# Third layer's local attention: 256 gathered keys in place of all 1601, batches unrolled four deep

**Trace summary.** The page is one execution under the profiler, slowest core; times in us unless marked ns, Lnnn a source line. Parts: engine busy times, 40 slices in busy tenths (PEclk is TensorE's granted clock), DMA queues, the critical chain, the costliest instruction groups (busy, mean ns, idle before and its releaser), DMA issues. The chain is left out here.

```text
span 3262.2 us, 60779 instructions
## 1 busy us (share of the span) xinstructions
PE 2777.9 (85%) x22767; PEld 1535.5 (47%) x22770; DVE 2369.5 (73%) x3332; ACT 2019.7 (62%) x4011; POOL 694.6 (21%) x599
## 2 busy tenths in 40 slices
PE   1899999994499999998689966759599999999398
PEld 1444444442244444443467744535344444444266
DVE  2788878875588888886566656756588888885587
ACT  1578778874278778787345532225377877877254
POOL 2122222210322222220321112314312222220132
PEclk9899989985599999998799978968789999997599
DMA  5322222200222222220200011100222222220100
GB/s 142 111 82 91 79 76 92 72 12 7 97 75 89 79 85 83 82 72 2 66 13 1 1 45 59 60 30 2 97 72 82 82 82 82 82 72 11 41 1 13
DMA packets 56017, 197.52 MB, mean 61 GB/s; under 512 B 6901, under 2 KB 26237, under 8 KB 55733
## 3 DMA queue, kind: packets, MB, share of 16 engines
q1 hardware_dynamic: 55732, 193.73, 18.2%
HBM read 127.09 MB, written 66.63 MB: 59 GB/s over the span
## 5 line engine op out<-in xcount | busy, mean ns | idle before, releaser
L761 DVE TENSOR_REDUCE L_partmax<-L_guard 128x2 f32<-128x804 f32 x1536 | 1480.4, 994 | 316.8 <-PE L_guard L574 284.5
L715 ACT ACTIVATE L_probs<-L_score 128x512 f32<-128x512 f32 (+1 forms) x2688 | 1364.1, 565 | 395.9 <-PE L_score L589 387.2
L607 PE MATMUL L_o_ps<-L_probs,L_vx 128*32 128x256 f32 (+1 forms) x9984 | 858.1, 418 | 15.9 <-issue 15.6
L589 PE MATMUL L_score<-L_qs,L_kst 32*128 32x256 f32 (+1 forms) x4992 | 778.0, 348 | 15.2 <-ACT L_probs L715 15.2
L574 PE MATMUL L_guard<-L_kst,L_qg 32*128 32x402 f32 x3072 | 694.3, 470 | 55.8 <-DMA L_kst<-key_stacks 41.7
L589 PEld LDWEIGHTS L_score<-L_qs,L_kst 32*128 32x128 f32 (+1 forms) x4992 | 490.9, 191 | 474.8 <-ACT L_probs L715 206.5
L574 PEld LDWEIGHTS L_guard<-L_kst,L_qg 32*128 32x128 f32 x3072 | 293.8, 195 | 194.6 <-DVE L_partmax L761 84.0
L607 PEld LDWEIGHTS L_o_ps<-L_probs,L_vx 128*32 128x32 f32 (+1 forms) x9984 | 205.0, 111 | 236.5 <-issue 137.2
L1459 ACT ACTIVATE e_gated<-e_g_ps 128x512 f32<-128x512 f32 x224 | 133.9, 598 | 262.2 <-PE e_g_ps L1371 261.9
L860 POOL CAST L_tqh<-L_tq 128x256 fp32r<-128x256 f32 x96 | 38.8, 405 | 1184.3 <-ACT L_tq L693 1183.9
L1526 DVE TENSOR_TENSOR e_hid<-e_gated,e_l_ps 128x512 f32<-128x512 f32 x224 | 154.2, 688 | 150.9 <-PE e_l_ps L1371 143.7
(11 more groups left out here) (335 smaller groups left out, 3257.4 us busy)
## 6 DMA issues: line engine op xcount, KB each, us to landing
L_kst<-key_stacks SPq DMA_DIRECT2D x96, 800.5 KB, 4.4
key_stacks<-L_khigh SPq DMA_DIRECT2D x48, 800.5 KB, 6.3
L_ctxT<-in_ctxT SPq DMA_DIRECT2D x24, 800.5 KB, 4.6
key_stacks<-L_klow SPq DMA_DIRECT2D x24, 800.5 KB, 7.5
w_ctxT<-in_ctxT SPq DMA_DIRECT2D x8, 800.5 KB, 6.5
e_w_stage<-in_L_experts SPq DMA_DIRECT2D x8, 768.0 KB, 4.3
w_ctxn<-in_ctx SPq DMA_DIRECT2D x8, 768.0 KB
key_stacks<-ones_line SPq DMA_DIRECT2D x6, 800.5 KB
```

Of the source, the lines that this page charges most:

```text
L589: done = nc.tensor.matmul(ps[0:chunk_rows(c), (c - 2 * i) * S:(c - 2 * i + 1) * S], kst[s % G][rows, keys(c)], qs[s % 2][rows, :], start=T ...
L607: last = nc.tensor.matmul(o_ps[32 * j:32 * j + 32, 0:S], vx[0:rows, g * J + j, c, :], probs[place][0:rows, c % 2, :], start=c == 0, stop=c ...
L715: nc.scalar.activation(probs[unit % PROBS][0:rows, :, :].rearrange("p c q -> p (c q)")[:, 0:wide], score_ps[n % SBANKS][0:rows, 0:wide], A ...
L761: nc.vector.tensor_reduce(partmax[:, q, 2 * half:2 * half + 2, run], bank(n)[:, :].rearrange("p (a w) -> p a w", a=2)[:, :, 0:RUN], axis=A ...
```

**Starting point.**

| | us |
|---|---|
| median of 3 runs | 3295.57 |
| lowest, highest | 3284.21, 3311.19 |
| the profiled execution's own time | 3263.96 |
| its span in the profile | 3262.2 |
| mean granted TensorE clock, as a share of full speed | 0.877 |

**Task.**

```python
# encoder_outputs: ctx_1024 (8, 1601, 128); decoder_h_t: layernorm(x) (8, 256, 128)
# p_t = condB_pt, drawn from 0 to 226.919; src_len from 1201 to 1601
idx = jnp.arange(l, dtype=jnp.float32)                       # l = 1601
attn_start = jnp.maximum(p_t - WINDOW, 0.0)                  # WINDOW = 16
attn_end = jnp.minimum(p_t + WINDOW, src_end)
mask = (idx[None, :] < attn_start[:, None]) | (idx[None, :] > attn_end[:, None])
score = jnp.einsum('nqh,hk,nlk->nql', decoder_h_t, W_a, encoder_outputs)
score = jnp.where(mask[:, None, :], -1000000000.0, score)
align = jax.nn.softmax(score, axis=2)
gauss = jnp.exp(-(idx[None, :] - p_t[:, None]) ** 2 / DEV_POW)   # DEV_POW = 128
align = align * gauss[:, None, :]
context = jnp.einsum('nql,nlh->nqh', align, encoder_outputs)
return jnp.tanh(jnp.concatenate([context, decoder_h_t], axis=2) @ W_c.T)
```

**Modification.**

`local_attention` is rewritten. For each batch a first key is computed on VectorE (the centre less 128, rounded, kept between 0 and 1345), and GpSimd issues two indirect transfers of 128 rows of 512 bytes each, at row numbers that VectorE wrote. These 256 keys are turned by TensorE and multiplied by the mask on VectorE as they leave PSUM. Masks for all batches are made at once. The keys outside the 256 enter the softmax's sum as one term. The Gaussian is a scale of the copy out of PSUM. All buffers in SBUF have one slice per batch, PSUM is used as four pairs of banks, and the loops are unrolled: in round i the engines work on the keys of batch i, scores of i-1, turning of i-2, context of i-3 and output of i-4.

The lines that the diff adds, cut (what it takes out is shown above):

```diff
+    SPAN = 2 * P
+    PLACE_LAG, TURN_LAG, CONTEXT_LAG, OUT_LAG = 1, 2, 3, 4
+    ROUNDS = B + OUT_LAG
...
+        after, valid, below = sb("after", [P, B, SPAN]), sb("valid", [P, B, SPAN]), sb("below", [P, B, SPAN])
+        window = sb("window", [P, B, 2, D])
+        aT = sb("aT", [P, B, S])
...
+        act_ps = [psum(f"act_ps{i}") for i in range(2)]
+        dve_ps = [psum(f"dve_ps{i}") for i in range(2)]
+        score_ps = [psum(f"score_ps{i}") for i in range(2)]
+        turned_ps = [psum(f"turned_ps{i}") for i in range(2)]
...
+        N_IN = 7
+        FIRST_STEPS = 10
+            sp.dma_start(centre[:, :], t["condB_pt"][None, :].to_broadcast([P, B])).then_inc(w_in, 16)
+            sp.dma_start(length_int[:, :], t["_lenS2"][None, :].to_broadcast([P, B])).then_inc(w_in, 16)
+            sp.dma_start(row[:, :], t["key_numbers"]).then_inc(w_in, 16)
+            sp.dma_start(number[:, :], t["numbers"][None, 0:SPAN].to_broadcast([P, SPAN])).then_inc(w_in, 16)
+            sp.dma_start(batch[:, :], t["numbers"][None, 0:B].to_broadcast([P, B])).then_inc(w_in, 16)
...
+            pool.wait_ge(placed, 1)
+            for b in range(B):
+                for half in range(2):
+                    nc.gpsimd.indirect_dma_start(
+                        out=window[:, b, half, :], out_offset=None,
+                        in_=t["ctx_1024"].rearrange("b l d -> (b l) d"),
+                        in_offset=bass.IndirectOffsetOnAxis(ap=place[:, b, half:half + 1], axis=0)).then_inc(window_in[b], 16)
+            for b in range(B):
+                pool.wait_ge(window_in[b], 32)
...
+            nc.vector.memset(floor[:, :], -MASKED).then_inc(floor_ready, 1)
+            dve.wait_ge(w_in, 16 * N_IN)
+            done(nc.vector.tensor_scalar(first[:, :], centre[:, :], float(P), 0.0, ALU.subtract, ALU.max))
+            done(nc.vector.tensor_scalar(first[:, :], first[:, :], float(L - SPAN), ROUND, ALU.min, ALU.add))
+            done(nc.vector.tensor_scalar(first[:, :], first[:, :], ROUND, None, ALU.subtract))
+            nc.vector.tensor_scalar(keyno[:, :, 0], first[:, :], row[:, 0:1], None, ALU.add)
+            done(nc.vector.tensor_scalar(keyno[:, :, 1], first[:, :], row[:, 0:1], float(P), ALU.add, ALU.add))
+            done(nc.vector.tensor_scalar(offset[:, :, :], by_half(batch), float(L), None, ALU.mult))
+            nc.vector.tensor_tensor(place[:, :, :], keyno[:, :, :], offset[:, :, :], ALU.add).then_inc(placed, 1)
+            done(nc.vector.tensor_tensor(gauss[:, :, :], keyno[:, :, :], by_half(centre), ALU.subtract))
+            done(nc.vector.tensor_tensor(gauss[:, :, :], gauss[:, :, :], gauss[:, :, :], ALU.mult))
+            nc.vector.tensor_copy(length[:, :], length_int[:, :])
...
+            nc.vector.tensor_tensor(start[:, :], start[:, :], first[:, :], ALU.subtract).then_inc(valid_ready, 1)
+            nc.vector.tensor_tensor(end[:, :], end[:, :], first[:, :], ALU.subtract).then_inc(valid_ready, 1)
+            dve.wait_ge(valid_ready, 2)
+            numbers = number[:, None, :].to_broadcast([P, B, SPAN])
+            nc.vector.tensor_tensor(after[:, :, :], numbers, by_key(start), ALU.is_ge).then_inc(valid_ready, 1)
+            nc.vector.tensor_tensor(valid[:, :, :], numbers, by_key(end), ALU.is_le).then_inc(valid_ready, 1)
+            dve.wait_ge(valid_ready, 4)
+            nc.vector.tensor_tensor(valid[:, :, :], valid[:, :, :], after[:, :, :], ALU.mult).then_inc(valid_ready, 1)
+            dve.wait_ge(valid_ready, 5)
+            nc.vector.tensor_scalar(below[:, :, :], valid[:, :, :], -1.0, MASKED, ALU.add, ALU.mult).then_inc(below_ready, 1)
+            def divide(b):
+                dve.wait_ge(exped, 3 * b + 3)
+                nc.vector.scalar_tensor_tensor(total[:, b, :], rest[:, b, :], float(L - SPAN), total[:, b, :], ALU.mult, ALU.add).then_inc(total_ready, 1)
+                dve.wait_ge(total_ready, b + 1)
+                nc.vector.reciprocal(inverse[:, b, :], total[:, b, :]).then_inc(inverse_ready, 1)
+                dve.wait_ge(inverse_ready, b + 1)
+                for q in range(QT):
+                    nc.vector.tensor_scalar(masked[:, b, q, :], masked[:, b, q, :], inverse[:, b, q:q + 1], None, ALU.mult).then_inc(aligned, 1)
+            def take_context(b):
+                n = DVE_RING["context", b]
+                dve.wait_ge(dve_filled, n + 1)
+                nc.vector.tensor_copy(cT[:, b, :], dve_ps[n % 2][:, 0:S]).then_inc(dve_taken, 1)
+            def take_keys(b):
+                n = DVE_RING["keys", b]
+                dve.wait_ge(dve_filled, n + 1)
+                nc.vector.tensor_tensor(keysT[:, b, :], dve_ps[n % 2][:, 0:SPAN], valid[:, b, :], ALU.mult).then_inc(dve_taken, 1)
+            def mask(b):
+                dve.wait_ge(scored, b + 1)
+                if b == 0:
+                    dve.wait_ge(below_ready, 1)
+                for q in range(QT):
+                    nc.vector.tensor_tensor_reduce(masked[:, b, q, :], score_ps[b % 2][:, q * SPAN:(q + 1) * SPAN], below[:, b, :], 1.0, -3.4e38,
+                                                   ALU.add, ALU.max, top_[:, b, q:q + 1]).then_inc(masked_ready, 1)
+                dve.wait_ge(masked_ready, QT * (b + 1))
+                nc.vector.tensor_scalar(minus[:, b, :], top_[:, b, :], -1.0, None, ALU.mult).then_inc(minus_ready, 1)
+            def add(b):
+                n = DVE_RING["added", b]
+                xs = m["x"][:, b * S:(b + 1) * S]
+                dve.wait_ge(dve_filled, n + 1)
+                nc.vector.tensor_tensor(xs, xs, dve_ps[n % 2][:, 0:S], ALU.add).then_inc(dve_taken, 1)
+            for i in range(ROUNDS):
+                if 0 <= i - TURN_LAG < B:
+                    divide(i - TURN_LAG)
+                if 0 <= i - CONTEXT_LAG < B:
+                    take_context(i - CONTEXT_LAG)
+                if i < B:
+                    take_keys(i)
+                if 0 <= i - PLACE_LAG < B:
+                    mask(i - PLACE_LAG)
+                if 0 <= i - OUT_LAG < B:
+                    add(i - OUT_LAG)
...
+            def exponentials(b):
+                act.wait_ge(minus_ready, b + 1)
+                for q in range(QT):
+                    nc.scalar.activation(masked[:, b, q, :], masked[:, b, q, :], ACT.Exp, bias=minus[:, b, q:q + 1],
+                                         accum_out=total[:, b, q:q + 1]).then_inc(exped, 1)
+                nc.scalar.activation(rest[:, b, :], minus[:, b, :], ACT.Exp, bias=floor[:, 0:1]).then_inc(exped, 1)
+            def take_out(b):
+                n = ACT_RING["out", b]
+                act.wait_ge(act_filled, n + 1)
+                nc.scalar.activation(hT[:, b, :], act_ps[n % 2][:, 0:S], ACT.Tanh).then_inc(act_taken, 1)
+            def take_turned(b):
+                act.wait_ge(turned, b + 1)
+                for half in range(2):
+                    nc.scalar.activation(alT[:, b, half, :], turned_ps[b % 2][:, half * S:(half + 1) * S], ACT.Copy,
+                                         scale=gauss[:, b, half:half + 1]).then_inc(alT_ready, 1)
...
+            for i in range(ROUNDS):
+                if i < B:
+                    take_a(i)
+                if 0 <= i - PLACE_LAG < B:
+                    exponentials(i - PLACE_LAG)
+                if 0 <= i - CONTEXT_LAG < B:
+                    take_out(i - CONTEXT_LAG)
+                if 0 <= i - TURN_LAG < B:
+                    take_turned(i - TURN_LAG)
...
+            def act_bank(n):
+                if n >= 2:
+                    pe.wait_ge(act_taken, n - 1)
+                return act_ps[n % 2]
+            def dve_bank(n):
+                if n >= 2:
+                    pe.wait_ge(dve_taken, n - 1)
+                return dve_ps[n % 2]
...
+            def turn_keys(b):
+                ps = dve_bank(DVE_RING["keys", b])
+                pe.wait_ge(window_in[b], 32)
+                for half in range(2):
+                    last = nc.tensor.transpose(ps[:, half * P:(half + 1) * P], window[:, b, half, :], ident[:, :])
+                last.then_inc(dve_filled, 1)
+            def scores(b):
+                pe.wait_ge(act_taken, ACT_RING["a", b] + 1)
+                pe.wait_ge(dve_taken, DVE_RING["keys", b] + 1)
+                if b >= 2:
+                    pe.wait_ge(masked_ready, QT * (b - 1))
+                for q in range(QT):
+                    last = nc.tensor.matmul(score_ps[b % 2][:, q * SPAN:(q + 1) * SPAN], aT[:, b, q * P:(q + 1) * P], keysT[:, b, :], start=True, stop=True)
+                last.then_inc(scored, 1)
+            def turn(b):
+                if b >= 2:
+                    pe.wait_ge(alT_ready, 2 * (b - 1))
+                pe.wait_ge(aligned, QT * (b + 1))
+                for half in range(2):
+                    for q in range(QT):
+                        last = nc.tensor.transpose(turned_ps[b % 2][:, half * S + q * P:half * S + (q + 1) * P],
```

(231 more changed lines are left out.)

84 lines of the change are left out of this document (21 added, 63 removed).

**Estimate beforehand.** It took the stage as bound by handing one batch between engines over single buffers. Start 20 us plus 12 rounds of 5.5 us (66) made 86; 223 - 86 saved 137, so 3295.6 became 3159 us, between 3125 and 3200.

**After the run.** The kernel now needs 5.1% less time.

The median went from 3303.38 us to 3133.21 us (4 runs each): a ratio of 0.949, with a 95% interval of 0.9406 to 0.9575. The prediction was 3159 us, between 3125 and 3200. Runs of one kernel differ by about 1%: the kernel before took 3284 to 3324 us here, and slower runs go with lower granted clocks (3253 us at 0.881 and 3294 us at 0.863 in the runs beside the experiments). So the gain is also read inside the two profiled executions: the span fell from 3262.2 to 3119.9 us, by 142.3.

The account below looks back on a forecast made before the run.

Parts of the forecast that it names:

- The size: Rewritten `local_attention` stage: falls from 223 to 86 us, saving 137 us of 3295.6.
- The start: Ahead of the rounds: loads 8.4 us at most, index arithmetic 2 us, masks about 9 us; 20 us in all.
- the four mask passes: Before the rounds: masks for all batches at once, passes of 2048 columns, about 9 us, first gathers landing beside them.
- Twelve rounds: After the start: 12 rounds estimated at 5.5 us each make 66 us.
- the way round over the engines: Within one round: scores, maximum, exponentials, copies, context, keys, scores again, over four engines in order; 5.5 us.
- The exponential and the maximum: Softmax, twice per batch: 1.63 and 1.83 us at 1601 columns become about 0.3 us each at 256.
- The step that failed: Old stage: bound by handing one batch between engines over single buffers, not one engine; 223.4 us, about 27 per batch.
- The rival: Indirect transfers occupy GpSimd some 12 us each, 192 for 16; rounds wait, time about 3290 us; within 1% given 0.02.

**Why the prediction was right in its sum and wrong in its reading.**

**The main cause is the column cut.** With 256 keys put into the old kernel, and its schedule kept, the stage fell from 223.4 to 81.2 us; the whole change made it 79.0. So 142.2 of 144.4 us came from width. Gathers, unrolling and depth together added 2.2, which is too little to be told from nothing here: the two kernels' medians were 3130 and 3133 us.

**The size was right.** The forecast took 137 us off the stage, and the traces show 144.4. The median moved by 170, from 3303 to 3133 us, inside the forecast range near its lower end; the stage explains 144 of it, and with the rest of the program alike in the profiles (3038.8 and 3040.9 us), what is left over is of the size of the spread between runs of one kernel (40 us for the kernel before).

**The terms.** The start was put at 20 us and took 17.8; in it the four mask passes, put at about 9 us, took 8.1. Twelve rounds (8 batches, each worked on in five rounds one after the other) were put at 5.5 us each, 66 in all, and took 61.2. That a round is set by the way round over the engines and not by one full engine was right: TensorE waited 1.95 us for ScalarE at the end of a full round, and no engine was busy for 75% of any measured stretch of the stage. Its length was not: at full clock it was 6.09 us. The exponential and the maximum, which both lie on that way and run twice per batch, did not shrink with the columns: 0.50 and 0.42 us where 0.3 was scaled from 1601 columns, 0.64 us a round. TensorE, put at under 3 us of work per batch, was busy for 4.2. The third and fourth rounds, with TensorE's granted clock at 0.63 to 0.78 from 1952 to 1980 us, took 7.0 and 8.5. What made up for it is that the pipeline's first and last rounds hold few steps, while the sum counted all twelve in full. So the good sum is in part two errors that cancelled.

**The step that failed** is the opening one: that the old stage was bound by handing one batch on between engines over single buffers. In its middle a batch took 22.7 us, and VectorE, busy 41.7 of 50 us there, was at work for some 19 of them (about 5 of these in operations held up by GpSimd, as told below); TensorE was busy 39.5 of 50. So the handing on left VectorE idle for some 4 us a batch. With 256 columns over the same single buffers a batch took 8.07 us, VectorE at work for some 5 and idle for some 3. What fell was the work, not the handing on. (No engine was full in either kernel, so the handing on is not nothing.) The prediction never priced depth and width apart, so its right sum rested on width while its reading praised depth. Two things hid this. The old schedule already worked on two batches at once; with no overlap at all the changed kernel's stage took 122.2 us, 43 more. And a deep pipeline over 8 batches must be filled: against the old schedule at 256 columns it saved 18.9 us between first and last add and paid 16.7 of it before the first add. Some 12 of the 16.7 are the filling and some 4 the preparation (masks for all batches, gathers): one batch at a time, behind the same preparation, had its first add after 31.2 us, the deep schedule after 43.6, the old one with 256 columns after 26.9.

**What the prediction overlooked** is a cost that the cut removed on the side. While GpSimd multiplied, VectorE's copy of 13 elements took 3.28 us and one of a batch's two divisions 3.35 in place of 1.05; with GpSimd's multiplications alone cut to 256 keys the old stage lost 26.0 us. How much of the 26.0 is the stretched operations, and how much GpSimd's own shorter work and the higher granted clock, was not separated. It lies within the 142.2 and is not beside it, since the column cut shortens the same multiplications. I had not read it from the old trace, though that copy stood there.

**The rival**, gathers that occupy GpSimd for 12 us each, did not come: 0.94 to 2.64 us each, 16 of them in 24 us. Plain loads in their place saved 3.5 us, all before the first add, and part of that goes with a higher granted clock.

**Left open.** Whether depth would have paid at 1601 columns was not tried. An estimate from the busy times: with TensorE's 156.3 us of work unchanged, overlap alone could have taken at most some 67 of the 223.4 us off, so it could not have given the 144. Nor was it tried to make the masks batch by batch in the deep schedule.

**What to carry to other kernels.**

When a rewrite changes both how much is computed and how it overlaps, price them apart: put the smaller work into the old schedule first, since that may be nearly the whole gain. A deeper pipeline over n items costs its fill plus (n - 1) periods, and with few items, or with preparation for all items put ahead, the fill can eat what the shorter period gains. Judge a stage by its own length in the trace when runs of the same kernel differ by more than the effect.

**What the runs showed of the hardware.**

In the kernel before, a GpSimd multiplication held a VectorE copy of 13 elements for 3.28 us, until both ended within 0.03 us; with that multiplication cut to 256 columns it took 0.42 (mean of five), and the last batch's copy in the old kernel, with no multiplication beside it, took 0.16. The Trainium skill, "SBUF — State Buffer", section "Who interferes with whom", says that VectorE's copies and scalar operations in a two-port mode and GpSimd share a pair of ports under an exclusive lock, held for a whole instruction. This trace agrees: the copy and the division were held, in turn, behind multiplications of 3.57 and 3.53 us.

GpSimd's gathers, issued one after the other, were unequal, as GpSimd's timeline of the changed kernel shows:

```profile
1943.02 1.18 POOL L1635 DMA_INDIRECT w_window<-in_ctx,w_place  x1 [48.61 <-DVE w_place L1666]
1944.51 2.64 POOL L1635 DMA_INDIRECT w_window<-in_ctx,w_place  x1 [0.30 <-issue]
1947.45 1.89 POOL L1635 DMA_INDIRECT w_window<-in_ctx,w_place  x1 [0.30 <-issue]
1949.64 2.58 POOL L1635 DMA_INDIRECT w_window<-in_ctx,w_place  x1 [0.30 <-issue]
1952.53 0.94 POOL L1635 DMA_INDIRECT w_window<-in_ctx,w_place  x1 [0.30 <-issue]
```

The second to fourth took 1.9 to 2.6 us while VectorE made its masks (1944.03 to 1952.11), the later ones 0.94. The changed kernel with one batch at a time shows the same (2.64, 1.89 and 2.58 us beside the masks). That they were held by VectorE was not isolated.

TensorE's granted clock was 0.59 to 0.76 in the middle of the stage with one batch at a time, where TensorE waited some 3.5 us for the division in each batch, and 0.90 in the second half of the deep schedule; such means lie between the levels of 1.2 and 2.4 GHz (0.50 and 1.00). A context product's matmul took 668 ns on average in the one and 484 in the other, so in this stage lost overlap went with two costs: waiting, and slower matmuls.
